# Row sums of the first adjacency panels on TensorE in four column groups, in a two-layer graph network

### Which function is being tuned?

```python
# x: (4096, 128), A = adj: (4096, 4096), all float32
A_hat = A + eye(4096)
deg = sum(A_hat, axis=1)
d = where(deg > 0, rsqrt(deg), 0)
x = layernorm(x + (d[:, None] * A_hat * d[None, :]) @ x @ W.T + b)        # layer 0
scale = 1 / (sum(A, axis=1) + beta)
agg = A @ x + beta[:, None] * x
x = layernorm(x + scale[:, None] * agg @ kernel + bias)                   # layer 1
```

### What was edited?

For panels 0 and 1 all eight blocks, for panel 2 blocks 4 to 7 and for panel 3 blocks 6 and 7 are no longer added by VectorE. TensorE multiplies each 128 x 2048 block by a 128 x 32 matrix of ones, as four matmuls whose outputs lie in four different groups of 32 partitions of one PSUM bank; the partial sums that VectorE still makes for panels 2 and 3 go in the same way. ScalarE copies the bank out, and a matmul by a vector that picks one partition of each group gives the row sums. The order of TensorE's work in stages 0 to 3 is written out (`s` a sum, `p` the part added by VectorE, `u` a use, `r` the row sums; first digit J, second I). Panels 4 to 6 keep the old sums, but their row-sum matmuls stand two uses sooner. The epilogue's pieces are placed later, up to `STORE1 = 22` half blocks behind.

```diff
 SAVE_AT, SCALE_AT = 1, 2
 ROWS_BEHIND = 5
 SPLIT_AHEAD, LATE_Y_AHEAD = 3, 6
-DIAGONAL_AHEAD, BETA_AHEAD = 2, 6
-COPY_OUT = 2
-RESIDUAL, STATS, MOMENTS, SHIFT = 4, 5, 6, 8
-NORMALISE, SPLIT_X1 = 10, 12
-STATS1, MOMENTS1, SHIFT1, NORMALISE1, STORE1, BIAS1 = 8, 10, 12, 13, 15, 14
+DIAGONAL_AHEAD, BETA_AHEAD = 3, 7
+COPY_OUT = 5
+RESIDUAL, STATS, MOMENTS, SHIFT = 8, 8, 9, 11
+NORMALISE, SPLIT_X1 = 12, 14
+STATS1, MOMENTS1, SHIFT1, NORMALISE1, STORE1, BIAS1 = 12, 15, 18, 20, 22, 15
 
...
 ORDER = list(FILLS)
 CHUNKS_IN = {4: 2, 5: 2, 6: 4}
+
+ADDED = {0: 0, 1: 0, 2: 4, 3: 6, 4: 8, 5: 8, 6: 8}
+SUMMED = [t for t in ADDED if ADDED[t] < NP]
+GROUPS = P // 32
+
+EARLY_ORDER = [
+    "s00 s10 s20 s30 s40 s50 s60 s70 r0",
+    "s01 s11 s21 u00 u01 s31 s41 s51 s61 s71 r1",
+    "u02 u11 u10 s42 s52 s62 p2 s72 r2",
+    "u12 u03 u13 u22 u21 s63 p3 s73 u20 r3 u23",
+]
+ROWSUM_BEHIND = 2
 
 
 class Use:
@@ -57,13 +69,24 @@
         self.waits = {}
 
 
+class Sum:
+    def __init__(self, kind, J, I):
+        self.kind, self.J, self.I = kind, J, I
+
+
 def sequence():
 
-    stages = []
-    for t in range(NP):
-        first = [0, 1][:max(t - 1, 0)] if t < LAST else [4, 5]
+    program = []
...
+    for t in range(len(program), NP):
+        first = [0, 1] if t < LAST else [4, 5]
         rest = [J for J in range(t) if J not in first] if t < LAST else [LAST - 1]
-        stages.append([Use(0, J, t) for J in first] + [Use(0, t - 1, I) for I in range(t - 1, -1, -1)] + [Use(0, J, t) for J in rest])
+        items = [Use(0, J, t) for J in first] + [Use(0, t - 1, I) for I in range(t - 1, -1, -1)] + [Use(0, J, t) for J in rest]
+        if t < FROM_ROWS:
+            items.insert(len(items) - ROWSUM_BEHIND, Sum("r", 0, t))
+        program.append(items)
...
 def degree_count(t, pos):
 
-    return (NP - 1) * t + max(pos, 1)
+    return sum(max(ADDED[r] - 1, 0) for r in range(t)) + max(pos, 1)
+
+
+def summed_count(t, pos):
+    return sum(NP - ADDED[r] for r in range(t)) + pos - ADDED[t] + 1
+
+
+def read_for_degrees(l):
+
+    if l.degree_pos < ADDED[l.I]:
+        return {"degrees": degree_count(l.I, l.degree_pos)}
+    return {"summed": summed_count(l.I, l.degree_pos)}
...
-        ones = sb("ones", [P, 1])
+        ones, picks = sb("ones", [P, 32]), sb("picks", [P, 1])
...
+        def sums_in(t):
+            return bank[LAST - t % 2] if t in SUMMED else bank[LAST]
+
...
+            nc.gpsimd.memset(picks[:, :], 0.0).then_inc(picks_zero, 1)
...
+            pool.wait_ge(picks_zero, 1)
+            pool.wait_ge(ident_done, 1)
+            for g in range(GROUPS):
+                pool.wait_ge(consts_set, 3 + g)
+                nc.gpsimd.memset(picks[32 * g:32 * g + 1, :], 1.0).then_inc(consts_set, 1)
+            pool.wait_ge(consts_set, 3 + GROUPS)
...
+
+            def copy_sums(n):
+                act.wait_ge(summed, summed_count(SUMMED[n], LAST))
+                nc.scalar.activation(fold_f[:, :], sums_in(SUMMED[n])[:, :], ACT.Copy).then_inc(sums_copied, 1)
 
...
+            for n in range(len(SUMMED)):
+                if n >= 1:
+                    act.wait_ge(rowsum_saved, n)
+                copy_sums(n)
...
+            for n in range(len(flow), len(flow) + 4):
+                behind(n, 0)
+                behind(n, 1)
...
 
+                if l.degree_pos < ADDED[l.I]:
+                    add_block(l)
+                if l.degree_pos == max(l.I, 1):
+                    own = load_stages[0][0] if l.I == 0 else l
+                    for name, count in read_for_degrees(l).items():
+                        vec.wait_ge(degrees if name == "degrees" else summed, count)
+                    vec.wait_ge(ident_done, 1)
+                    vec.wait_ge(block_in[own.slot], own.arrived)
+                    nc.vector.tensor_tensor(diagonal(own.slot), diagonal(own.slot), ident_wide, ALU.add).then_inc(diagonal_ready, 1)
+
+            def add_block(l):
                 if l.degree_pos == 0:
                     return
                 vec.wait_ge(block_in[l.slot], l.arrived)
                 if l.degree_pos == 1:
-                    if l.I >= 1:
-                        vec.wait_ge(folded, l.I)
+                    vec.wait_ge(folded, sum(ADDED[r] == NP for r in range(l.I)))
+                    vec.wait_ge(part_summed, sum(0 < ADDED[r] < NP for r in range(l.I)))
...
@@ -464,12 +536,6 @@
                     vec.wait_ge(degrees, degree_count(l.I, l.degree_pos) - 1)
                     first = part
                 nc.vector.tensor_tensor(part, first, slot_of(l.slot), ALU.add).then_inc(degrees, 1)
-                if l.degree_pos == max(l.I, 1):
-
-                    own = diagonal(other.slot if l.I == 0 else l.slot)
-                    vec.wait_ge(degrees, degree_count(l.I, l.degree_pos))
-                    vec.wait_ge(ident_done, 1)
-                    nc.vector.tensor_tensor(own, own, ident_wide, ALU.add).then_inc(diagonal_ready, 1)
...
 
             def fold(t):
 
+                if t in SUMMED:
+                    return
                 vec.wait_ge(degrees, degree_count(t, NP - 1))
...
-                        if STATS1 <= o < STATS1 + 2:
-                            row_stats(e, range(2 * (o - STATS1), 2 * (o - STATS1) + 2))
+                        if o in (STATS1, STATS1 + 2):
...
+            for n in range(len(flow), len(flow) + 4):
+                behind(n, 0)
+                behind(n, 1)
...
-            def sum_degrees(t):
-
-                pe.wait_ge(folded, t + 1)
-                if t >= 1:
+            def sum_over(t, block, stop=False):
+
+                for g in range(GROUPS):
+                    last = nc.tensor.matmul(sums_in(t)[32 * g:32 * g + 32, :], ones[:, :], block[:, g * B:(g + 1) * B],
+                                            start=t not in begun, stop=stop)
+                begun.add(t)
+                return last
+
+            def sum_block(l):
+                pe.wait_ge(block_in[l.slot], l.arrived)
+                if l.I >= 2:
+                    pe.wait_ge(rowsum_saved, l.I - 1)
+                sum_over(l.I, slot_of(l.slot), l.degree_pos == LAST).then_inc(summed, 1)
+
+            def sum_part(t):
+                pe.wait_ge(degrees, degree_count(t, ADDED[t] - 1))
+                sum_over(t, part).then_inc(part_summed, 1)
+
+            def row_sums(t):
+
+                if t in SUMMED:
+                    pe.wait_ge(sums_copied, SUMMED.index(t) + 1)
+                    column = picks[:, :]
+                else:
+                    pe.wait_ge(folded, t + 1 - len(SUMMED))
                     pe.wait_ge(rowsum_saved, t)
+                    column = ones[:, 0:1]
                 for g in range(T):
-                    last = nc.tensor.matmul(bank[LAST][:, g:g + 1], fold_f[:, g * P:(g + 1) * P], ones[:, :],
+                    last = nc.tensor.matmul(sums_in(t)[:, g:g + 1], fold_f[:, g * P:(g + 1) * P], column,
                                             start=True, stop=True)
                 last.then_inc(rowsum_ready, 1)
...
-            pe.wait_ge(consts_set, 1)
-            for t in range(FROM_ROWS):
-                for u in stages[t]:
-                    layer0_block(u)
-                sum_degrees(t)
+            pe.wait_ge(consts_set, 3 + GROUPS)
+            row_block = {(l.J, l.I): l for row in load_stages for l in row if l.degree_pos is not None}
+            for items in program[:FROM_ROWS]:
+                for item in items:
+                    if isinstance(item, Use):
+                        layer0_block(item)
+                    elif item.kind == "s":
+                        sum_block(row_block[item.J, item.I])
+                    elif item.kind == "p":
+                        sum_part(item.I)
+                    else:
+                        row_sums(item.I)
```

More of the change, by code:

```diff
@@ L57, in __init__ @@
         self.waits = {}
+class Sum:
+    def __init__(self, kind, J, I):
+        self.kind, self.J, self.I = kind, J, I
 def sequence():
-    stages = []
-    for t in range(NP):
-        first = [0, 1][:max(t - 1, 0)] if t < LAST else [4, 5]
+    program = []
+    for items in EARLY_ORDER:
+        kinds = [(w[0], int(w[1:-1] or 0), int(w[-1])) for w in items.split()]
+        program.append([Use(0, J, I) if kind == "u" else Sum(kind, J, I) for kind, J, I in kinds])
+    for t in range(len(program), NP):
+        first = [0, 1] if t < LAST else [4, 5]
         rest = [J for J in range(t) if J not in first] if t < LAST else [LAST - 1]
-        stages.append([Use(0, J, t) for J in first] + [Use(0, t - 1, I) for I in range(t - 1, -1, -1)] + [Use(0, J, t) for J in rest])
+        items = [Use(0, J, t) for J in first] + [Use(0, t - 1, I) for I in range(t - 1, -1, -1)] + [Use(0, J, t) for J in rest]
+        if t < FROM_ROWS:
+            items.insert(len(items) - ROWSUM_BEHIND, Sum("r", 0, t))
+        program.append(items)
     flow = []
@@ L73, in sequence @@
         flow[-1].completes = NP + s
-    return stages, flow
+    return program, flow
```

(37 more changed lines are left out.)

### Where does the old version spend its time?

How to read it: one execution, slowest core, us unless ns; L and a number is a source line. 1 busy time by engine, 2 the same in 40 slices (tenths; PEclk the granted TensorE clock), 3 DMA queues, 4 the chain that set the end, 5 groups by cost and what they waited for, 6 DMA issues and landing times.

```text
span 502.4 us, 4726 instructions
## 1 busy us (share of the span) xinstructions
PE 420.1 (84%) x1592; PEld 293.7 (58%) x1592; DVE 421.0 (84%) x569; ACT 255.2 (51%) x329; POOL 48.8 (10%) x57
## 2 busy tenths in 40 slices
PE   0053758999967978899899996999999999999992
PEld 0031424444445546567776774687878788888871
DVE  3969797979499589959956988998989898998982
ACT  1000000002536128637627886987968779696951
POOL 0000000000200020001001122102020110102020
PEclk9998796999988989899999998999999999999998
DMA  8999999299994899999748874899999999996000
GB/s 346 408 421 421 418 367 424 110 421 411 400 357 187 335 420 384 417 412 360 307 155 279 316 280 166 298 349 389 355 388 352 387 351 391 361 393 253 20 20 23
DMA packets 24504, 161.41 MB, mean 321 GB/s; under 512 B 2848, under 2 KB 3104, under 8 KB 5408
## 3 DMA queue, kind: packets, MB, share of 16 engines
q1 hardware_dynamic: 23328, 159.02, 80.7%
q10 hardware_dynamic: 1152, 2.10, 1.1%
HBM read 159.01 MB, written 2.10 MB: 321 GB/s over the span
## 4 chain that ended last, share of the span: by engine, by line
PE 44%; DVE 35%; issue 6%; POOL 5%; ACT 4%; DMA 4%; SPq 1%; POOLq 0%; DVEq 0%; ACTq 0%
PE bank L690 15%; DVE low_blocks L479 14%; DVE work L466 11%; PE bank L705 9%; PE bank L706 9%; PE bank L707 9%; DMA early_blocks<-adj_in 4%; POOL power L324 2%; DVE work L542 2%; ACT hi_a L350 2%; PE bank L725 2%; DVE stats L553 2%; PE bank L737 1%; POOL rstd L333 1%; ACT feat L374 1%
## 5 line engine op out<-in xcount | busy, mean ns | idle before, releaser
L479 DVE TENSOR_TENSOR low_blocks<-blocks,hi_a 128x1024 fp32r<-128x1024 f32 x176 | 208.8, 1215 | 16.2 <-ACT hi_a L350 16.0
L350 ACT ACTIVATE hi_a<-blocks 128x1024 fp32r<-128x1024 f32 x176 | 176.4, 1050 | 37.0 <-PE bank L707 35.6
L705 PE MATMUL bank<-hi_a,hi_x 128*128 128x512 f32 x256 | 103.7, 405 | 7.3 <-DVE low_blocks L479 6.8
L706 PE MATMUL bank<-low_blocks,hi_x 128*128 128x512 f32 x256 | 100.4, 392 | 0.0
L707 PE MATMUL bank<-hi_a,lo_x 128*128 128x512 f32 x256 | 100.3, 392 | 0.0
L690 PE MATMUL bank<-blocks,scaled 128*128 128x512 f32 x208 | 96.4, 616 | 0.0
L705 PE MATMUL bank<-hi_a,hi_y 128*128 128x512 f32 x128 | 55.5, 434 | 16.4 <-DVE low_blocks L479 11.0
L690 PEld LDWEIGHTS bank<-blocks,scaled 128*128 128x128 f32 x208 | 40.8, 199 | 47.5 <-issue 47.0
L466 DVE TENSOR_TENSOR work<-work,blocks 128x2048 f32<-128x2048 f32 x29 | 66.4, 2289 | 1.6 <-DMA blocks<-adj_in 0.2
L705 PEld LDWEIGHTS bank<-hi_a,hi_x 128*128 128x128 f32 x256 | 48.4, 189 | 26.0 <-DVE low_blocks L479 15.6
L355 ACT ACTIVATE late_y_blocks<-late_y_blocks 128x2048 f32<-128x2048 f32 x1 | 1.9, 1910 | 118.0 <-DMA late_y_blocks<-rows_in 118.0
(11 more groups left out here) (65 smaller groups left out, 365.8 us busy)
## 6 DMA issues: line engine op xcount, KB each, us to landing
blocks<-adj_in SPq DMA_DIRECT2D x120, 1024.0 KB, 5.5
early_blocks<-adj_in SPq DMA_DIRECT2D x12, 1024.0 KB, 13.1
staging_blocks<-adj_in SPq DMA_DIRECT2D x5, 1024.0 KB, 10.9
blocks<-rows_in SPq DMA_DIRECT2D x5, 1024.0 KB, 9.1
late_y_blocks<-adj_in SPq DMA_DIRECT2D x4, 1024.0 KB, 5.8
feat<-x_in SPq DMA_DIRECT2D x8, 256.0 KB, 13.1
out<-work ACTq DMA_DIRECT2D x8, 256.0 KB, 3.7
late_y_blocks<-rows_in SPq DMA_DIRECT2D x1, 1024.0 KB, 16.5
```

What stands on the lines that cost most here:

```text
L350: nc.scalar.activation(hi_a[:, half % NHI, :], slot_of(u.load.slot)[:, h * HALF:(h + 1) * HALF], ACT.Copy).then_inc(hi_ready, 1)
L479: nc.vector.tensor_tensor(low_of(u.load.slot)[:, here], slot_of(u.load.slot)[:, here], hi_a[:, half % NHI, :].bitcast(f32), ALU.subtract). ...
L705: nc.tensor.matmul(dst[:, :], hf, ha, start=start and kk == 0, stop=False)
L706: nc.tensor.matmul(dst[:, :], hf, la, start=False, stop=False)
```

### How fast was the old version?

| | before |
|---|---|
| median of 3 runs | 505.2 us (504.38 to 505.55) |
| the profiled execution | 504.16 us, span 502.4 us |
| mean granted TensorE clock | 0.955 |
| TensorE matmul busy | 420.1 us, 84% |
| VectorE busy | 421.0 us, 84% |
| ScalarE busy | 255.2 us, 51% |
| DMA | 161.41 MB, mean 321 GB/s |

### Did it help?

Faster: a run takes 2.4% less time than it did.

The changed kernel took 492.56 us (median of 4 runs, 490.37 to 494.31) against 504.79 us before (504.04 to 505.55): a ratio of 0.9759 (95% interval 0.9724 to 0.9793), 12.2 us less. The profiled execution took 491.76 us, its span is 489.9 us.

What follows compares the result with a forecast made beforehand. Row sums, then loads, were taken to bound the kernel until about 80 us, TensorE afterwards; gains of 5 to 6, 4 and 2 us less 1 to 2 made about 10.5 off 505.2: 494.7 us, range 486 to 503.5.

Steps and rivals of the forecast that it cites:

- The four column groups run side by side and the sums keep pace with the loads: TensorE, early block sums: with four column groups side by side a block costs about 1 us, so sums match loads.
- The rival of groups that run one after another: TensorE: a block's sum costs 3.9 us, more than its 2.5 us load; about 535 us; chance of slower 0.15.
- Stages 0 to 3 gain 5 to 6 us: TensorE, stages 0 to 3: panel 2's row sums come about 10 us sooner, leaving a gain of 5 to 6 us.
- A VectorE without a backlog wins about 2 us of the idling in stages 4 to 6: Stages 4 to 6: VectorE without a backlog of adds wins perhaps 2 us of the idling.
- The later epilogue pieces win back about 4 us: Epilogue, 300 to 320 us: later pieces win back most of TensorE's 5.5 us of idling, say 4 us.
- The last store but one costs 1 to 2 us at the end: Kernel's end: the last store but one now lies behind the last matmul, costing 1 to 2 us.

### Why was the prediction right in its total and wrong in its terms?

The forecast was 494.7 us, in a range of 486 to 503.5 us; 492.56 us were measured. Direction and size held. Two terms of the sum did not, and that their errors nearly cancelled was luck.

The main cause of the measured gain is that the row sums of panels 4 to 6 stand two uses sooner in TensorE's order, and that with the early sums on TensorE VectorE has their folds ready by then. With only that placing undone, the changed kernel took 504.14 us, as long as the kernel before (504.54 us beside it), instead of 492.56 us. With the epilogue pieces at their old places the same undoing cost 12.6 us (499.97 against 487.41 us).

- *The four column groups run side by side and the sums keep pace with the loads: right.* A block's four matmuls took 1.06 us together at the full clock and 1.94 us at half of it, a use of four full-width matmuls 3.5 us, a load 2.5 us. The Trainium skill, in "TensorE: Matmul & The Clock Gate", section "Why this matters for your kernels", gives 2.38 times for three tiles of 32 output columns side by side. The trace agrees in kind, with 3.5 / 1.06 = 3.3 times for four. The rival of groups that run one after another, with its 535 us, needed 3.9 us a block.
- *Stages 0 to 3 gain 5 to 6 us: nearly right.* The row sums of panel 2 came 7.9 us sooner, not 10. By the program five uses now stand before them, where six stood; at 3.5 us a use, that and the sums among the uses of stage 3 take most of the 7.9 us back. With the sums and the new order of these stages alone the kernel took 499.97 us, 4.6 us less than before, and the lead at the first projection was also 4.6 us: stages 4 to 7 added nothing to it. The sums and the new order were not tried apart.
- *A VectorE without a backlog wins about 2 us of the idling in stages 4 to 6: this is the step that failed, for it took the relief of VectorE as the cause and gave the moved row sums no price.* VectorE's timeline of the kernel before already showed it: after the folds of panels 4 and 5, VectorE stood 5.42 and 6.08 us until TensorE had done their row sums, while TensorE waited for a fold only at panels 0 to 2.

```profile
126.12 0.69 DVE L488 TENSOR_TENSOR fold_f<-work 128x512 f32<-128x512 f32 x1
...
132.23 0.16 DVE L495 COPY rowsum<-bank 128x4 f32<-128x4 f32 x1 [5.42 <-PE bank L725]
...
174.58 0.16 DVE L495 COPY rowsum<-bank 128x4 f32<-128x4 f32 x1 [6.08 <-PE bank L725]
```

So an earlier fold alone could win nothing there, and it won nothing. With the sums alone on TensorE it had folded panel 4 at 118.3 us, but TensorE, which works in a fixed order, came to the row-sum matmuls only at 126.25 us, after two more uses; VectorE waited 8.93 us for them. With the two uses moved behind them it waited 2.07 us, and the scaled features of the panel were ready 7.8 us sooner. The sooner place without the relief (497.35 us) is worth only 7.2 us, for there TensorE comes to the row sums before VectorE has folded and waits 2.25 and 0.97 us. Both together, with the old epilogue, gained 17.1 us, 5.4 more than 4.6 and 7.2 together. Such a pair had to be read from the timeline: what releases the row sums, and what stands before them in TensorE's order.
- *The later epilogue pieces win back about 4 us: wrong in sign.* With the old places put back the changed kernel took 487.41 us, so the later ones cost 5.2 us; with the row sums late as well they cost 4.2 us (504.14 against 499.97 us). The idea was sound in part: the stretch that it aimed at, from the eighth projection to the ninth, fell from 32.4 to 30.7 us, by 1.7 and not by 4. With the layer-1 normalising pieces two half blocks later still, the kernel took 484.75 us, and between the first and the last projection it needed 228.7 us where the old places need 233.0, 4.3 less. The forecast did not check what the new numbers bring together on one engine. The normalising pieces of one panel, 20 half blocks behind, fall on the copy of the next, 5 half blocks behind its own end and 16 after the first; ScalarE normalised first, TensorE waited for the copy (6.7 us in all, against 0.7 with the old places), and in the 5 us with one such wait its mean granted clock was 0.71. The six panel intervals of layer 1 so disturbed took 143.3 us, against 139.1 with the old places and 136.0 with the normalising later still.
- *The last store but one costs 1 to 2 us at the end: not seen.* From the last projection to the end 9.5 us passed before (492.91 to 502.4) and 9.4 us after (480.47 to 489.9).

So 4.6 us from the early sums, 12.6 us from the sooner row sums on top of them and a loss of 5.2 us in the epilogue make the 12 us. The forecast had 5 to 6, 2 and 4, less 1 to 2; the middles of these add to 10.0 us, a little less than its 10.5.

Open: of the 5.2 us between the two epilogues the profiles show 3.1 us after the first projection; 2.0 us lie before it. They are there already at the row sums of panel 5 (157.90 against 155.83 us), before any piece of the epilogue, so the epilogue does not explain them. The four runs of the changed kernel spread over 3.9 us, so this may be scatter; by the intervals of the two ratios the cost lies between 2 and 7 us. From the first projection to the eighth the later places took 2.3 us more (41.2 against 38.9 us), and they still do with the normalising later; which piece does it was not isolated. Nor was it why the copy at its old place, with all other pieces late, cost 6.2 us where layer 1 begins; that kernel took 492.84 us.

### What carries over to other kernels?

Work taken off a busy engine gains nothing where its result already waits for a reader in another engine's fixed order: find where the result is ready and where it is first read, and if the reader is the later, move it up. When pieces are scheduled by offsets, take the offsets modulo the period and see which pieces of neighbouring rounds meet on one engine, and which of them another engine waits for. A total that comes out right may hide two wrong terms; undoing each part alone shows it.

### What was not expected of the hardware?

While TensorE had little but the block sums to do, with gaps of up to 1.4 us between them, its granted clock was at 0.50 (1.2 GHz) from 20 to 35 us, although it was busy 3.2 to 4.3 us in each 5:

```profile
20.00:25.00 5.00, 3.24 (x20) 0.50 1.04 398
25.00:30.00 5.00, 4.28 (x20) 0.50 1.02 422
30.00:35.00 5.00, 3.97 (x20) 0.51 1.02 424
35.00:40.00 5.00, 5.00 (x16) 1.00 0.99 407
```

It cost little there, since a sum of 1.93 us still ends before the next load of 2.5 us. From 5 to 10 us the record says 1.00, though the first sums took 1.93 us, as they did at 0.50:

```profile
5.00:10.00 5.00, 3.71 (x16) 1.00 1.00 421
```

```profile
5.85 1.93 PE L793 MATMUL bank<-late_y_blocks,ones 128*32 128x512 f32 x8 [5.85 <-DMA late_y_blocks<-adj_in]
```

That the clock was low there too is a reading of the duration, which no run here checks.
